# Constant lines of the key stacks for the first batch alone, its stack sent out in two parts, and first values a chunk per guard unit

## The chip, the cores and the metric

The kernel runs on one core of one Trainium2 chip. The metric is the device time in microseconds (us); lower is better. The kernel is one long program: four transformer layers, one after the other.

## The reference, cut to what matters

The input x is [8 batches, 256 tokens, 128]. Layers 0, 1 and 3 add a cross-attention of each batch to 1601 context rows (ctx_1024), with 16 heads of width 8:

```
q, k, v = split_heads(layernorm(x) @ Wq.T + bq), split_heads(ctx @ Wk.T + bk), split_heads(ctx @ Wv.T + bv)
scores = (einsum('bhqd,bhkd->bhqk', q, k) * tau + delta[:, None, None, :]) / sqrt(8)
x = x + einsum('bhqk,bhkd->bhqd', softmax(scores), v) @ Wo.T + bo
```

delta is [8, 1601]: one line for each batch, the same for all heads and in all three layers. Layer 2 is a local attention. Each attention is followed by a feed-forward part (a quantised one in layer 0, experts in the others). The change touches the setup and the three cross-attentions.

## The kernel before

**The key stacks.** `key_stacks` is a tensor in device memory, [8 batches, 16 heads, 32 lines, 1601 keys] in float32. Of the 32 lines of a head, 24 are the key's 8 elements three times (high part, low part, high part), lines 24 and 25 are the high and the low part of delta, and lines 26 to 31 are ones. The queries are laid out to match, so that one product over 32 lines gives scores with delta and the row maximum already in them. A group g of four heads is 128 lines, and is read back into the tile `kst[g]` ([128, 1601]) ahead of its use. The steps of a layer are s = 0 to 31: batch s // 4, group s % 4.

**Setup** (before the first layer). The SP queue loads x, delta, the identity and tau; sends nine small transfers of the query biases from device memory to device memory (L235), and three of zeros from a tile of 32 partitions (L239); then six transfers of ones for all 8 batches (L241, 128 lines of 6.4 KB each, from `ones_line` with 128 partitions), then the delta lines (L244): high and low, each for 8 batches x 16 heads, where each of 8 partitions is read 16 times. VectorE makes the ones, and the high and low parts of delta once all loads have landed (L253, L255). The engines meet at the end of the setup, SP clears semaphores, and layer 0's block begins.

**Layer 0's start.** SP issues loads: wk, bk, ctxT (the context of batch 0, 800 KB), wq_in, bq, wv, wo, bv, bo (L529 to L539). TensorE makes the keys of batch 0 out of ctxT (L666), four products of 512 keys; ScalarE moves them to `kfull` (L824); GpSimd makes `khigh` and `klow` (L937, L939); SP writes them to `key_stacks` in three transfers of 128 partitions (L518) and, when those have landed and `rows_out` says that all constant lines have, fills kst[0] to kst[3] (L526). In parallel, VectorE and ScalarE compute the layer norm (L320 to L335), TensorE turns it (L384), and the first queries follow.

**The guard phase.** For each step the maximum of each row of scores is found first, from 16 guard units: a unit is two products over 32 lines each into a pair of PSUM banks (L715), which VectorE reduces (L576). There are two pairs, so unit k waits for the reduction of unit k-2. For step 0 of a layer nothing else runs yet but the values: the values of batch 0 are 13 chunks of 128 keys (L669), made in four groups V0 to V3 (4, 4, 4 and 1 chunks) behind guard units 3, 6, 9 and 12. Then the maxima are joined (L585), turned (L702) and added to the queries (L593), and the scores of step 0 begin. From there on guards of the next steps (from period 5 of step s those of step s+2), scores, exponentials and values are interleaved in an order written out by hand, and each batch's keys and stack are made a batch ahead. SP's order for it is: the context of batch b+1; `write_stacks(b + 1)`; `fill_stack(b + 1, 0)`, and so on. The stacks of layers 1 and 3 for batch 0 are written by the attention before them.

Of the kernel before, what the change touches and what calls it, by code (L numbers as in the profile page):

```python
# [15 lines left out]
F32 = mybir.dt.float32  # L16
# [100 lines left out]
FIRST_VALUES = {3: "V0", 6: "V1", 9: "V2", 12: "V3"}  # L117
# [8 lines left out]
def rings(first_keys, batches):  # L126

    score, guard = {}, {}
    for name in (*first_keys, *FIRST_QUERIES, *FIRST_VALUES.values()):  # L130
        score[-1, name] = len(score)
    for k in range(GUARDS):
        guard[0, k] = len(guard)
    guard[0, "R"] = len(guard)
    for k in range(AHEAD):
        guard[1, k] = len(guard)
    for h in (0, 1):
        score[0, h] = len(score)
    for s in range(STEPS):
        for i in range(PERIODS):  # L140
            for h in (2, 3):
                score[s, J * i + h] = len(score)
            to, first, past = guards_in(s, i)
            for k in range(first, past) if to < STEPS else ():
                guard[to, k] = len(guard)
            if i == TURN and s + 1 < STEPS:
                guard[s + 1, "R"] = len(guard)
            s2, i2 = next_scores(s, i)
            for h in (0, 1) if s2 < STEPS else ():
                score[s2, J * i2 + h] = len(score)  # L150
            for name in side_items(s, i, batches):
                score[s, name] = len(score)
            for name in late_items(s, i):
                guard[s, name] = len(guard)
    score[STEPS, "AT"] = len(score)
    for name in ("T", "WO"):
        guard[STEPS, name] = len(guard)
    return score, guard
# [6 lines left out]
def build(nc, t, out):  # L165
# [12 lines left out]
    with top:  # L178
# [10 lines left out]
        for layer in (0, 1, 3):  # L189
            m[f"bq{layer}"] = nc.dram_tensor(f"L{layer}_bq_stacks", (P, G), F32, kind="Internal").ap()  # L190
        m["rows_out"] = sem("rows_out")
        m["bq_out"] = sem("bq_out")
        rows = top.enter_context(ExitStack())
        setup(nc, t, m, stack, sem, sb, rows)
        for layer in (0, 1):
            attention(nc, t, m, stack, layer, {0: 1, 1: 3}[layer])
            if layer == 0:
                rows.close()
                quantised_ffn(nc, t, m)
            else:  # L200
                norm(nc, t, m, "L1f", False)
                experts(nc, t, m, 1)
# [4 lines left out]
        attention(nc, t, m, stack, 3, None)  # L207
# [5 lines left out]
def setup(nc, t, m, stack, sem, sb, rows):  # L213

    with ExitStack() as ctx:
# [9 lines left out]
        def _(sp):  # L225
# [4 lines left out]
            sp.dma_start(m["tau"][:, :], t["condB_tau"][None, :].to_broadcast([P, B])).then_inc(loaded, 16)  # L230
            for layer in (0, 1, 3):
                source = t[f"L{layer}_bq_rows"].rearrange("(a j e) g -> a j e g", a=3, j=J)
                place = m[f"bq{layer}"].rearrange("(j r) g -> j r g", j=J)
                for part in range(3):
                    sp.dma_start(place[:, part * DK:(part + 1) * DK, :], source[part]).then_inc(m["bq_out"], 16)  # L235
            sp.wait_ge(stepped, 2)
            for layer in (0, 1, 3):
                place = m[f"bq{layer}"].rearrange("(j r) g -> j r g", j=J)
                sp.dma_start(place[:, 3 * DK:32, :], zero[0:32, :]).then_inc(m["bq_out"], 16)  # L239
            for r in range(3 * DK + 2, 32):  # L240
                sp.dma_start(stack[:, :, r, :], ones[:, :]).then_inc(m["rows_out"], 16)  # L241
            sp.wait_ge(summed, 2)
            for r, half in ((3 * DK, high), (3 * DK + 1, low)):
                sp.dma_start(stack[:, :, r, :], half[:, None, :].bitcast(F32).to_broadcast([B, H, L])).then_inc(m["rows_out"], 16)  # L244
            sp.wait_ge(loaded, 4 * 16)

        @block.vector
        def _(dve):
# [9 lines left out]
            nc.vector.tensor_reduce(m["one_rows"][:, :], columns[:, :, 3 * DK:3 * DK + 2], axis=AX.XY, op=ALU.add)  # L258

# [163 lines left out]
def attention(nc, t, m, stack, layer, following):  # L423
# [7 lines left out]
    with ExitStack() as ctx:  # L431
# [39 lines left out]
        w_in, ctx_in, stack_out, wk_in, next_in = sem("w_in"), sem("ctx_in"), sem("stack_out"), sem("wk_in"), sem("next_in")  # L471
        kst_in = [sem(f"kst_in{g}") for g in range(G)]
# [38 lines left out]
        def _(sp):  # L511
# [3 lines left out]
            def write_stacks(b):  # L515
                sp.wait_ge(klow_ready, split(b))
                for part, half in enumerate((khigh, klow, khigh)):
                    sp.dma_start(stack[b % B, :, part * DK:(part + 1) * DK, :], half[:, :].bitcast(F32)).then_inc(stack_out, 16)  # L518

            def fill_stack(b, g):  # L520
                if split(b):
                    sp.wait_ge(stack_out, 48 * split(b))
                sp.wait_ge(m["rows_out"], ROWS_OUT)
# [27 lines left out]
            load_context(1)  # L551
            for b in range(B - 1):
# [90 lines left out]
        def _(pe):  # L643
# [10 lines left out]
            def keys_or_values(name, b, n):  # L654
                ps = score_bank(n)
                c = int(name[1])
                if c == 0 and (name[0] == "K" or not own_keys):
# [12 lines left out]
                last.then_inc(score_filled, 1)  # L670

# [91 lines left out]
            for k in range(GUARDS):  # L763
                guard(0, k)
                if k in FIRST_VALUES:
                    keys_or_values(FIRST_VALUES[k], 0, SCORE_RING[-1, FIRST_VALUES[k]])
# [46 lines left out]
        def _(act):  # L813
# [62 lines left out]
            for name in FIRST_VALUES.values():  # L876
# [1114 lines left out]
```

## Time and profile before

| | us |
|---|---|
| median of 3 runs | 3003.35 (3001.93 to 3016.29) |
| profiled execution, its own time | 3010.35 |
| its span (first to last instruction) | 3008.6 |
| TensorE busy | 2606.3 (87%) |
| VectorE busy | 2239.2 (74%) |
| ScalarE busy | 1982.8 (66%) |

The page divides the span into 40 slices of 75 us. All times in rows are counted from the span's start. A group of instructions in the timeline has its start, its busy time, and behind it in brackets how long the engine had been idle and what ended that. SPq rows are DMA issues: their time is what the issue took on the queue and not the transfer.

### The profile page before, as it was taken

Reading aid. Unit: us, or ns where it says so; the run is one execution under the profiler, and the core shown is the slowest. Engines: PE = TensorE matmul, PEld = TensorE weight load, DVE = VectorE, ACT = ScalarE, POOL = GpSimd, SP = SyncE. Lnnn points to the kernel's source line nnn. Section 1 sums busy time; section 2 is a strip of 40 time slices with the busy share of each in tenths; the row PEclk is TensorE's granted clock in tenths of the full one; section 3 lists DMA queues with packets and bytes.
Section 4 is the critical chain, followed back from the end, with each engine's and each line's share of the span. In section 5 each row is a group of like instructions: output and inputs, shape, how many; then the busy total and the mean of one; then the engine's idle time right before and its main releaser. Section 6 shows DMA issues by size and latency. Waiting matters only on the chain. (4 is left out here: it accounts for less than half of the span.)

```text
span 3008.6 us, 59425 instructions
## 1 busy us (share of the span) xinstructions
PE 2606.3 (87%) x22335; PEld 1450.1 (48%) x22338; DVE 2239.2 (74%) x3236; ACT 1982.8 (66%) x4003; POOL 670.7 (22%) x621
## 2 busy tenths in 40 slices
PE   0799999997499999999679996568799999997498
PEld 0444444443244444444356775445444444443376
DVE  2688888884778888888466666457788888884687
ACT  1488888886458888888544554335588888876355
POOL 1322222220232222222042110224422222210222
PEclk9699999997579999999679998759699999997699
DMA  5322222220122222222020000000222222210100
GB/s 131 122 90 88 84 85 88 89 85 12 62 68 89 89 89 89 89 84 72 12 65 11 1 1 5 15 22 4 102 89 89 88 84 81 85 63 2 43 1 14
DMA packets 43342, 186.51 MB, mean 62 GB/s; under 512 B 7292, under 2 KB 14204, under 8 KB 43060
## 3 DMA queue, kind: packets, MB, share of 16 engines
q1 hardware_dynamic: 42548, 181.70, 18.4%
q8 instruction: 177, 2.90, 0.4%
q0 software_dynamic: 512, 1.05, 0.1%
q14 instruction: 105, 0.86, 0.1%
HBM read 116.11 MB, written 66.63 MB: 61 GB/s over the span
## 5 line engine op out<-in xcount | busy, mean ns | idle before, releaser
L576 DVE TENSOR_REDUCE L_partmax<-L_guard 128x2 f32<-128x804 f32 x1536 | 1471.8, 993 | 261.9 <-PE L_guard L715 237.5
L866 ACT ACTIVATE L_probs<-L_score 128x512 f32<-128x512 f32 (+1 forms) x2688 | 1365.2, 566 | 304.7 <-PE L_score L730 293.2
L748 PE MATMUL L_o_ps<-L_probs,L_vx 128*32 128x256 f32 (+1 forms) x9984 | 821.7, 402 | 3.2 <-issue 3.1
L730 PE MATMUL L_score<-L_qs,L_kst 32*128 32x256 f32 (+1 forms) x4992 | 751.5, 336 | 2.9 <-ACT L_probs L866 2.6
L715 PE MATMUL L_guard<-L_kst,L_qg 32*128 32x402 f32 x3072 | 697.8, 457 | 44.6 <-DMA L_kst<-key_stacks 17.9
L730 PEld LDWEIGHTS L_score<-L_qs,L_kst 32*128 32x128 f32 (+1 forms) x4992 | 466.4, 184 | 461.4 <-ACT L_probs L866 214.1
L715 PEld LDWEIGHTS L_guard<-L_kst,L_qg 32*128 32x128 f32 x3072 | 290.6, 188 | 182.3 <-issue 107.6
L1535 ACT ACTIVATE e_gated<-e_g_ps 128x512 f32<-128x512 f32 x224 | 134.0, 598 | 264.4 <-PE e_g_ps L1447 264.1
L748 PEld LDWEIGHTS L_o_ps<-L_probs,L_vx 128*32 128x32 f32 (+1 forms) x9984 | 200.4, 109 | 204.6 <-issue 96.8
L1602 DVE TENSOR_TENSOR e_hid<-e_gated,e_l_ps 128x512 f32<-128x512 f32 x224 | 153.9, 687 | 153.2 <-PE e_l_ps L1447 145.2
L925 POOL CAST L_tqh<-L_tq 128x256 fp32r<-128x256 f32 x96 | 38.2, 398 | 1008.3 <-ACT L_tq L844 1007.9
L1588 DVE TENSOR_TENSOR e_hid_low<-e_hid,e_hid_high 128x512 fp32r<-128x512 f32 x224 | 221.6, 989 | 15.4 <-ACT e_hid_high L1521 15.1
L1561 POOL TENSOR_TENSOR e_xc_low<-e_xc,e_xc_high 128x512 fp32r<-128x512 f32 x96 | 126.4, 1316 | 380.9 <-ACT e_xc_high L1515 380.1
L912 POOL TENSOR_TENSOR L_vx<-L_vc,L_bv 128x416 f32<-128x416 f32 x96 | 101.6, 1069 | 275.1 <-PE L_o_ps L748 164.6
L666 PE MATMUL L_score<-L_ctxT,L_wk 128*128 128x512 f32 x192 | 98.2, 598 | 60.2 <-DMA L_ctxT<-in_ctxT 60.2
L1521 ACT ACTIVATE e_hid_high<-e_hid 128x512 fp32r<-128x512 f32 x224 | 139.3, 622 | 1.9 <-DVE e_hid L1602 1.9
L1445 PE MATMUL e_y_ps<-e_hid_high,e_w_high 128*128 128x512 f32 x224 | 102.2, 456 | 31.5 <-DVE e_hid_low L1588 31.1
L1387 POOL TENSOR_TENSOR e_w_low<-e_w_stage,e_w_high 128x1536 fp32r<-128x1536 f32 (+2 forms) x24 | 50.4, 2100 | 312.3 <-ACT e_w_high L1383 311.6
L669 PE MATMUL L_score<-L_wv,L_ctxT 128*128 128x128 f32 (+1 forms) x624 | 102.8, 308 | 0.0
L669 PEld LDWEIGHTS L_score<-L_wv,L_ctxT 128*128 128x128 f32 (+1 forms) x624 | 81.9, 203 | 29.6 <-issue 21.4
L1445 PE MATMUL e_l_ps<-e_xc_high,e_w_high 128*128 128x512 f32 x224 | 93.5, 417 | 2.9 <-POOL e_xc_low L1561 2.9
L824 ACT ACTIVATE L_kfull<-L_score,L_bk 128x512 f32<-128x512 f32 x96 | 57.7, 602 | 56.3 <-PE L_score L666 56.0
(311 smaller groups left out, 2832.2 us busy)
## 6 DMA issues: line engine op xcount, KB each, us to landing
L_kst<-key_stacks SPq DMA_DIRECT2D x96, 800.5 KB, 4.4
key_stacks<-L_khigh SPq DMA_DIRECT2D x48, 800.5 KB, 6.7
L_ctxT<-in_ctxT SPq DMA_DIRECT2D x26, 800.5 KB, 4.4
key_stacks<-L_klow SPq DMA_DIRECT2D x24, 800.5 KB, 7.6
e_w_stage<-in_L_experts SPq DMA_DIRECT2D x8, 768.0 KB, 4.3
key_stacks<-ones_line SPq DMA_DIRECT2D x6, 800.5 KB
e_w_stage<-in_L_experts SPq DMA_DIRECT2D x8, 384.0 KB, 4.7
e_w_stage<-in_L_experts SPq DMA_DIRECT2D x8, 192.0 KB, 3.8
```

The lines of the kernel that those rows point to most:

```text
L576: nc.vector.tensor_reduce(partmax[:, q, 2 * half:2 * half + 2, run], bank(n)[:, :].rearrange("p (a w) -> p a w", a=2)[:, :, 0:RUN], axis=A ...
L669: last = nc.tensor.matmul(ps[0:chunk_rows(chunk), i * P:(i + 1) * P], ctxT[:, keys(chunk)], wv[:, :], start=True, stop=True)
L715: last = nc.tensor.matmul(ps[:, 512 * a:512 * a + RUN], qg[s % 2][rows, q * P:(q + 1) * P], kst[g][rows, RUNS[run]:RUNS[run] + RUN], start ...
L730: done = nc.tensor.matmul(ps[0:chunk_rows(c), (c - 2 * i) * S:(c - 2 * i + 1) * S], kst[s % G][rows, keys(c)], qs[s % 2][rows, :], start=T ...
L748: last = nc.tensor.matmul(o_ps[32 * j:32 * j + 32, 0:S], vx[0:rows, g * J + j, c, :], probs[place][0:rows, c % 2, :], start=c == 0, stop=c ...
L866: nc.scalar.activation(probs[unit % PROBS][0:rows, :, :].rearrange("p c q -> p (c q)")[:, 0:wide], score_ps[n % SBANKS][0:rows, 0:wide], A ...
L1445: nc.tensor.matmul(out, w[0], x[0], start=start, stop=False)
L1521: nc.scalar.activation(hid_high[v % BUFS][:, :], hid[v % 2][:, :], ACT.Copy).then_inc(hid_high_ready, 1)
L1535: nc.scalar.activation(gated[v % 2][:, :], g_ps[v % 2][:, :], ACT.Silu).then_inc(silu_done, 1)
L1561: nc.gpsimd.tensor_tensor(xc_low[e % BUFS][:, :], xc[e % 2][:, :], xc_high[e % BUFS][:, :].bitcast(F32), ALU.subtract).then_inc(xc_low_rea ...
L1588: nc.vector.tensor_tensor(hid_low[v % BUFS][:, :], hid[v % 2][:, :], hid_high[v % BUFS][:, :].bitcast(F32), ALU.subtract).then_inc(hid_low ...
L1602: nc.vector.tensor_tensor(hid[v % 2][:, :], gated[v % 2][:, :], l_ps[v % 2][:, :], ALU.mult).then_inc(hid_ready, 1)
```

## The change

1. The setup's SP queue writes the constant lines of batch 0 only: six transfers of ones (16 lines each, from partitions 0 to 15) and two of delta (16 lines each, all read from partition 0). They count on a new semaphore `first_rows_out`. A new function `later_rows` writes those of batches 1 to 7; in layer 0 SP calls it right after it has issued the context of batch 1.
2. The query biases' twelve small transfers go from SP's queue to ScalarE's.
3. The stack of batch 0 is written in six transfers: the first four heads (partitions 0 to 31) on the semaphore `first_out`, then the other twelve. kst[0] waits for the first three alone.
4. In all three cross-attentions the 13 chunks of the first values are made one behind each of guard units 0 to 12, and no longer in four groups. V0 of a later batch no longer waits for the context, which K0 has waited for.

```diff
@@ setup
+            sp.wait_ge(stepped, 2)
+            for r in range(3 * DK + 2, 32):
+                sp.dma_start(stack[0, :, r, :], ones[0:H, :]).then_inc(m["first_rows_out"], 16)
+            sp.wait_ge(summed, 2)
+            for r, half in ((3 * DK, high), (3 * DK + 1, low)):
+                sp.dma_start(stack[0:1, :, r, :], half[0:1, None, :].bitcast(F32).to_broadcast([1, H, L])).then_inc(m["first_rows_out"], 16)
+            sp.wait_ge(loaded, 4 * 16)
+
+        @block.scalar
+        def _(act):
...
-                    sp.dma_start(place[:, part * DK:(part + 1) * DK, :], source[part]).then_inc(m["bq_out"], 16)
-            sp.wait_ge(stepped, 2)
+                    act.dma_start(place[:, part * DK:(part + 1) * DK, :], source[part]).then_inc(m["bq_out"], 16)
+            act.wait_ge(stepped, 1)
...
-                sp.dma_start(place[:, 3 * DK:32, :], zero[0:32, :]).then_inc(m["bq_out"], 16)
-            for r in range(3 * DK + 2, 32):
-                sp.dma_start(stack[:, :, r, :], ones[:, :]).then_inc(m["rows_out"], 16)
-            sp.wait_ge(summed, 2)
-            for r, half in ((3 * DK, high), (3 * DK + 1, low)):
-                sp.dma_start(stack[:, :, r, :], half[:, None, :].bitcast(F32).to_broadcast([B, H, L])).then_inc(m["rows_out"], 16)
-            sp.wait_ge(loaded, 4 * 16)
+                act.dma_start(place[:, 3 * DK:32, :], zero[0:32, :]).then_inc(m["bq_out"], 16)
...
+def later_rows(sp, m, stack, ones, high, low):
+    for r, half in ((3 * DK, high), (3 * DK + 1, low)):
+        sp.dma_start(stack[1:B, :, r, :], half[1:B, None, :].bitcast(F32).to_broadcast([B - 1, H, L])).then_inc(m["rows_out"], 16)
+    for r in range(3 * DK + 2, 32):
+        sp.dma_start(stack[1:B, :, r, :], ones[0:(B - 1) * H, :]).then_inc(m["rows_out"], 16)
@@ attention, SP
             def write_stacks(b):
                 sp.wait_ge(klow_ready, split(b))
+                if b == 0:
+                    for part, half in enumerate((khigh, klow, khigh)):
+                        sp.dma_start(stack[0, 0:J, part * DK:(part + 1) * DK, :], half[0:ROWS, :].bitcast(F32)).then_inc(first_out, 16)
+                rest = J if b == 0 else 0
                 for part, half in enumerate((khigh, klow, khigh)):
-                    sp.dma_start(stack[b % B, :, part * DK:(part + 1) * DK, :], half[:, :].bitcast(F32)).then_inc(stack_out, 16)
+                    sp.dma_start(stack[b % B, rest:H, part * DK:(part + 1) * DK, :], half[rest * DK:P, :].bitcast(F32)).then_inc(stack_out, 16)
...
             load_context(1)
+            if own_keys:
+                later_rows(sp, m, stack, *fixed)
@@ attention, TensorE
             for k in range(GUARDS):
                 guard(0, k)
-                if k in FIRST_VALUES:
-                    keys_or_values(FIRST_VALUES[k], 0, SCORE_RING[-1, FIRST_VALUES[k]])
+                if k < KC:
+                    first_value(k)
```

`first_value(chunk)` makes one chunk's product; chunks 0 to 3 go to V0's bank, and so on, and the last chunk of a bank counts it as filled.

## Rows read from the trace of the kernel before

**Rows 1.** The page: TensorE's granted clock in tenths, by 40 slices.

```profile
PEclk9699999997579999999679998759699999997699
```

**Rows 2.** Timeline of the first 90 us, TensorE, VectorE, ScalarE and GpSimd.

```profile
9.69 1.82 DVE L255 TENSOR_TENSOR delta_low<-delta,delta_high 8x1601 fp32r<-8x1601 f32 x1
...
32.64 0.96 DVE L335 TENSOR_TENSOR L_norm_xn<-L_norm_xn,L_norm_stat 128x768 f32<-128x768 f32 x1
...
60.20 4.83 PE L666 MATMUL L_score<-L_ctxT,L_wk 128*128 128x512 f32 x8 [60.20 <-DMA L_ctxT<-in_ctxT]
...
61.76 0.76 POOL L946 COPY L_wq<-L_wq_in 128x128 f32<-128x128 f32 x3 [37.74 <-DMA L_bo<-in_L_xcond_bo]
...
67.48 3.56 POOL L939 TENSOR_TENSOR L_klow<-L_kfull,L_khigh 128x1601 fp32r<-128x1601 f32 x1
```

**Rows 3.** The same timeline, DMA issues of SP.

```profile
19.49 1.40 SPq L244 DMA_DIRECT2D key_stacks<-delta_low  x1
22.07 0.34 SPq L529 DMA_DIRECT2D L_wk<-in_L_WkT  x1
...
23.73 2.44 SPq L513 DMA_DIRECT2D L_ctxT<-in_ctxT  x1
...
71.06 0.61 SPq L518 DMA_DIRECT2D key_stacks<-L_khigh  x1
...
81.04 2.07 SPq L526 DMA_DIRECT2D L_kst<-key_stacks  x4
```

**Rows 4.** Windows: the last two figures are the DMA share and GB/s.

```profile
28.00:56.00 28.00, 0.00 (x0) 0.00 (x0) 4.25 (x14) 1.54 (x3) 0.00 (x0) 1.00 0.54 68
```

**Rows 5.** Packets of 13 to 20 us, while ones are written.

```profile
DMA packets 498, 2.77 MB, mean 395 GB/s; under 512 B 66, under 2 KB 66, under 8 KB 498
...
q1 hardware_dynamic: 498, 2.77, 97.2%
```

**Rows 6.** Packets of 33 to 40 us, while delta lines are written.

```profile
DMA packets 128, 0.36 MB, mean 51 GB/s; under 512 B 72, under 2 KB 72, under 8 KB 128
...
q1 hardware_dynamic: 128, 0.36, 49.5%
```

**Rows 7.** Packets of 12.2 to 12.7 us, one transfer of zeros (L239).

```profile
DMA packets 36, 0.00 MB, mean 1 GB/s; under 512 B 36, under 2 KB 36, under 8 KB 36
```

**Rows 8.** Timeline of layer 0's guard phase, the first groups and the last value chunk.

```profile
85.59 0.71 PE L715 MATMUL L_guard<-L_kst,L_qg 32*128 32x402 f32 x4 [17.94 <-DMA L_kst<-key_stacks]
...
88.35 0.70 PE L715 MATMUL L_guard<-L_kst,L_qg 32*128 32x402 f32 x2 [0.20 <-DVE L_partmax L576]
...
88.98 2.08 PE L669 MATMUL L_score<-L_wv,L_ctxT 128*128 128x128 f32 x8
...
91.73 2.80 DVE L576 TENSOR_REDUCE L_partmax<-L_guard 128x2 f32<-128x804 f32 x3 [1.63 <-PE L_guard L715]
...
102.28 0.69 PE L669 MATMUL L_score<-L_wv,L_ctxT 128*65 128x128 f32 x2
...
102.90 1.25 PE L715 MATMUL L_guard<-L_kst,L_qg 32*128 32x402 f32 x4
...
106.48 0.19 DVE L585 TENSOR_REDUCE nm<-L_partmax 128x8 f32<-128x32 f32 x1
```

**Rows 9.** Windows: layer 1's guard phase and layer 0's step 0 (third last figure: clock).

```profile
826.00:847.80 21.80, 14.39 (x58) 9.02 (x58) 15.07 (x17) 3.35 (x5) 11.61 (x10) 0.56 0.18 63
...
106.50:122.60 16.10, 15.10 (x84) 6.69 (x88) 9.86 (x12) 7.89 (x14) 5.51 (x3) 0.52 0.01 4
```

**Rows 10.** Timeline: SP's context and stack of batch 1.

```profile
103.00 0.33 SPq L513 DMA_DIRECT2D L_ctxT<-in_ctxT  x1
135.54 0.53 SPq L518 DMA_DIRECT2D key_stacks<-L_khigh  x1
...
146.95 5.27 SPq L526 DMA_DIRECT2D L_kst<-key_stacks  x2
```

**Rows 11.** Timeline: the join in period 5 of step 2.

```profile
167.65 0.19 DVE L585 TENSOR_REDUCE nm<-L_partmax 128x8 f32<-128x32 f32 x1
```

More of the change, by code:

```diff
@@ L116 @@
 FIRST_KEYS, FIRST_QUERIES = ["K0", "K1", "K2", "K3"], ["Q0", "Q1"]
-FIRST_VALUES = {3: "V0", 6: "V1", 9: "V2", 12: "V3"}
+FIRST_VALUES = ["V0", "V1", "V2", "V3"]
 def next_scores(s, i):
@@ L129, in rings @@
     score, guard = {}, {}
-    for name in (*first_keys, *FIRST_QUERIES, *FIRST_VALUES.values()):
+    for name in (*first_keys, *FIRST_QUERIES, *FIRST_VALUES):
         score[-1, name] = len(score)
@@ L190, in build @@
             m[f"bq{layer}"] = nc.dram_tensor(f"L{layer}_bq_stacks", (P, G), F32, kind="Internal").ap()
+        m["first_rows_out"] = sem("first_rows_out")
         m["rows_out"] = sem("rows_out")
@@ L193, in build @@
         rows = top.enter_context(ExitStack())
-        setup(nc, t, m, stack, sem, sb, rows)
+        fixed = setup(nc, t, m, stack, sem, sb, rows)
         for layer in (0, 1):
-            attention(nc, t, m, stack, layer, {0: 1, 1: 3}[layer])
+            attention(nc, t, m, stack, layer, {0: 1, 1: 3}[layer], fixed)
             if layer == 0:
@@ L206, in build @@
         experts(nc, t, m, 2)
-        attention(nc, t, m, stack, 3, None)
+        attention(nc, t, m, stack, 3, None, fixed)
         norm(nc, t, m, "L3f", True)
@@ L258, in _ @@
             nc.vector.tensor_reduce(m["one_rows"][:, :], columns[:, :, 3 * DK:3 * DK + 2], axis=AX.XY, op=ALU.add)
+    return ones, high, low
+def later_rows(sp, m, stack, ones, high, low):
[3 more added lines that the diff above has]
+        sp.dma_start(stack[1:B, :, r, :], ones[0:(B - 1) * H, :]).then_inc(m["rows_out"], 16)
 def clear(nc, sems):
@@ L420, in _, with attention @@
             parts.tensor(pe)
-def attention(nc, t, m, stack, layer, following):
+def attention(nc, t, m, stack, layer, following, fixed):
     tag = f"L{layer}"
@@ L516, in write_stacks @@
                 sp.wait_ge(klow_ready, split(b))
+                if b == 0:
+                    for part, half in enumerate((khigh, klow, khigh)):
+                        sp.dma_start(stack[0, 0:J, part * DK:(part + 1) * DK, :], half[0:ROWS, :].bitcast(F32)).then_inc(first_out, 16)
+                rest = J if b == 0 else 0
                 for part, half in enumerate((khigh, klow, khigh)):
-                    sp.dma_start(stack[b % B, :, part * DK:(part + 1) * DK, :], half[:, :].bitcast(F32)).then_inc(stack_out, 16)
+                    sp.dma_start(stack[b % B, rest:H, part * DK:(part + 1) * DK, :], half[rest * DK:P, :].bitcast(F32)).then_inc(stack_out, 16)
             def fill_stack(b, g):
-                if split(b):
+                if split(b) and b == g == 0:
+                    sp.wait_ge(first_out, 48)
+                elif split(b):
                     sp.wait_ge(stack_out, 48 * split(b))
-                sp.wait_ge(m["rows_out"], ROWS_OUT)
+                if b == 0:
+                    sp.wait_ge(m["first_rows_out"], ROWS_OUT)
+                else:
+                    sp.wait_ge(m["rows_out"], ROWS_OUT)
                 if b > 0:
@@ L656, in keys_or_values @@
                 c = int(name[1])
-                if c == 0 and (name[0] == "K" or not own_keys):
+                if name == "K0":
                     pe.wait_ge(ctx_in, 16 * b + 16)
@@ L670, in keys_or_values, with first_value @@
                 last.then_inc(score_filled, 1)
+            def first_value(chunk):
+                n = SCORE_RING[-1, f"V{chunk // 4}"]
+                ps = score_bank(n) if chunk % 4 == 0 else score_ps[n % SBANKS]
+                if chunk == 0:
+                    pe.wait_ge(ctx_in, 16)
+                done = nc.tensor.matmul(ps[0:chunk_rows(chunk), chunk % 4 * P:(chunk % 4 + 1) * P], ctxT[:, keys(chunk)], wv[:, :], start=True, stop=True)
+                if chunk % 4 == 3 or chunk == KC - 1:
+                    done.then_inc(score_filled, 1)
             def queries(s, n):
@@ L875, in _ @@
                 take_queries(int(name[1]), SCORE_RING[-1, name])
-            for name in FIRST_VALUES.values():
+            for name in FIRST_VALUES:
                 take_values(int(name[1]), 0, SCORE_RING[-1, name])
```

1 line of the change is left out of this document (added).

## The prediction, made before the changed kernel was run

> **What bounds the kernel now.** I read the page first (the clock line, [rows 1]), then the timeline of the first 130 us engine by engine and queue by queue [rows 2, 3], because every edit but the last acts there; then what the DMA engines did in it [rows 4 to 7]; then the guard phases [rows 8, 9]; last what the moved lines could meet in batch 0 [rows 10, 11]. From layer 0's first scores on, the kernel is TensorE and VectorE work without gaps worth naming, so I expect time gained ahead of the first score to reach the end one for one.
>
> The reader should see that TensorE's first product starts at 60.20 and waited for ctxT alone [rows 2]. ctxT was issued at 23.73 [rows 3], so it took 36.4 us to land, where the same load issued at 103.00 takes 4.4. What stood ahead of it are the constant lines. The ones go fast: 2.77 MB in 7 us at 97% share [rows 5], that is 7 x 16 x 0.972 / 432 lines = 0.25 us of an engine for a line of 6404 bytes. The delta lines don't: from 28 to 56 us the share is 0.54 and the rate 68 GB/s, other small loads included [rows 4]; in 33 to 40 us 0.36 MB, 56 lines, took 7 x 16 x 0.495 = 55 us of engines [rows 6], so 0.99 us a line, four times as long, on 8 engines of 16. After ctxT comes a fixed chain: keys, kfull, khigh, klow, ending at 71.04 (10.84 us after ctxT) [rows 2]; SP writes at 71.06 and can load kst[0] only at 81.04 [rows 3]; the first guard product starts at 85.59 [rows 8], 14.5 us after klow. The guard phase then takes 85.59 to 106.45 [rows 8].
>
> **Edit 1 and 2, the setup.** Now SP writes ones from 4.8 us on (its four loads are issued by then): six issues of 0.45 to 1.1, done before 11.51, when the low half of delta is ready [rows 2]. Two more issues at about 0.6 (0.35 to 1.4, [rows 3]) end at 12.7, where before SP was done at 20.89. Meeting and clearing took 20.89 to 22.07 [rows 3], so layer 0's block starts at 13.9, 8.2 us earlier. ScalarE issues twelve small transfers at some 0.6 us each, 7.4 us from 0.8 on: done at 8.3, beside the loads, with nothing queued behind them. The norm ended at 33.60 [rows 2], so now at 25.4.
>
> When does ctxT land? Between an issue and its first packet lie 2 us (the zeros were issued at 10.38 and moved at 12.3, [rows 7]). Delta's two transfers start at 13.5 and hold 32 lines, all from partition 0. The cost of many engines on one partition is not in the trace. A line of ones also comes from one partition, in 0.25 us, so one partition gives 26 GB/s. The lower bound is two lines for each of 16 engines at 0.99, 2 us; the upper is 32 lines one behind the other at 0.99, 32 us. I take 32 x 0.25 = 8 us: in the delta transfer 8 partitions gave 8 lines in 0.99 us, 2 per 0.25 us, so sets of partitions share one line's rate, and a single partition still has that of its set. Delta ends at 21.5, wk and bk (0.2), ctxT with 8 lines per engine (2.0) and 0.5 to land: 24.2. That is 60.2 - 24.2 = 36.0 us earlier (42 with the lower bound, 12 with the upper). 
> The other loads of layer 0 were issued at 4.8 us each, while delta lines stood ahead in the queue; without that each takes 0.47 as in layer 1, and bo lands near 26, ahead of kfull (29.9). GpSimd's queue stays as it is: its wq copies waited for bo until 61.76 [rows 2] and had 2.2 us to do before kfull; that still fits. klow is ready at 24.2 + 10.84 = 35.0.
>
> **Edit 3, the stack in two parts.** It removes the wait of kst[0] for 12 of 16 heads, and adds three issues (0.6 each). How many engines move a transfer? The zeros came from 32 partitions into a place with 4 outer blocks, 32 packets, and left 36 [rows 7]: four small ones more, a completion for each of 4 engines. Delta, 8 outer blocks, ran on 8 [rows 4]. The first part has just the zeros' form: 32 partitions into 4 heads x 8 lines. So I take 4 engines: 96 lines, 24 each, 6.0 us. Started at 35.9 (71.06 to 72.0 before), ended at 41.9, landed a us later as before: kst[0] is issued at 43.0. But the rest (12 heads, 12 engines, 24 lines each) stands on the same four engines, until 47.9; kst[0]'s 8 lines there end at 49.9, landed 50.4. That is 15.4 us behind klow where before it was 14.5: **the split costs 0.9 us** instead of saving. With 16 engines for both parts kst[0] would be through at 36 + 6 + 2 + 0.5 = 44.5, so 6 us better. At the 0.33 us a line that the stack's write took over its 8.0 us it is 4 us worse. The Trainium skill (DMA: Bandwidth & Descriptors, the section on why a DMA increments its semaphore by 16) says that the engine count is the largest number up to 16 that divides the outermost sizes of both sides; by it 4 and 12 engines come out, where an even spread over 16 would give the 44.5.
>
> **Edit 4, values between the guards.** Before, a group of four chunks (2.01 us from 88.98 to the next guard at 90.99) left VectorE idle for 1.63 us, three times [rows 8], at half clock in all three layers (0.50, 0.56 in layer 1, [rows 9]). VectorE's floor is 16 x 0.93 = 14.8 us plus the start; the phase took 20.9. Now TensorE sets the pace: guard to value 0.63 (88.35 to 88.98), a lone chunk to the next guard 0.62 (102.28 to 102.90) [rows 8]. Guard 12 is at 15.0, guard 13 at 16.25, its reduction ends 1.74 later, two more at 0.93: 19.9, gain 1.0. At a quarter of a group's 2.01 for a chunk it is 18.3, gain 2.5. I take 1.3 per layer, nearer the lone chunk, since each chunk is now a lone one: 3.9 for three layers. The lost overlap is in it: units 0 and 1 ran side by side in 0.71 [rows 8], and now have a chunk between them.
>
> **later_rows.** At no cost, hidden under step 0 to 2: counted from the context issue, delta's 32 lines on each of 7 engines at 0.99 (31.7) start at 4.3, 42 ones lines per engine take 10.5, so done at 46.5; the stack of batch 1, issued at 32.5 [rows 10], lies behind them and lands at 53.5 (before 43.9), kst[0] at 58. The first guard of step 4, which needs it, comes with the join at 167.65 [rows 11], 64.6 after the context issue. Slack 16 becomes 6.6; were that cover gone, each us more would cost one.
>
> **Sum:** 36.0 - 0.9 + 3.9 = 39.0 us. The profiled execution's span of 3008.6 becomes 2969.6; that execution took 3010.35, 7 us over the median of the runs shown, so from the median 3003.35 I get **2964**. The clock adds noise: from 106.5 to 122.6 it was 0.52 [rows 9], and this step took 23.8 us (join to join) instead of 19. If it rises 5 us sooner or later in each layer, that is 1.7 us each.
>
> **Rivals.**
> - First part spread over 16 engines (an even spread; against it the 36 packets of [rows 7]): 6 us better, 2958. 10%.
> - Reading one partition keeps 0.99 us a line, one behind the other: ctxT 24 us later, 2988. For it: nobody reads a single partition in this trace; against it the ones' 0.25. 7%.
> - The moved lines run on fewer engines: 7 for the ones as well (96 lines each, 24 us instead of 10.5) makes kst[0] of batch 1 late by 13.5 - 6.6 = 7 us, 2971. For it: 7 outer blocks; against it: the ones for 8 batches used all 16 [rows 5]. 10%. If all 896 lines went to one engine (7 has no other divisor than 1 and itself), that engine would be busy for 896 x 0.25 = 224 us, 130 over what the gain and the slack cover: about 3095, slower. It decides from 86 us on the busiest engine. 2%.
> - ctxT isn't what holds layer 0's start, and the gain ends at the norm's shift of 8.2 plus 3: 2992. Against it: 60.2 us of waiting with the norm done at 33.6 [rows 2]. 3%.
>
> My forecast with its own spread (2955 to 2974) has 68%. The range, 2950 to 2980, holds it and the first and third rival, with the stack's slow bound (-4). Faster by over 0.5% (15 us, about what a measurement here can tell from no change) is all but the last two: 0.95, with 0.02 for within and 0.03 for slower.
>
> **What would show it.** ctxT's wait ends near 24 us; klow near 35; kst[0]'s first product near 50, with the DMA share low (4 engines) at the end of it; value chunks and guards at 1.25 us a unit, VectorE idle 0.3 between reductions; no wait of L715 for kst in batch 1; steps of 19 us as before. It is wrong if the one-partition read is slow, or if the start's clock falls under the keys (4.83 us for them would be 8.3).

## The result, and where the time went

| | us |
|---|---|
| kernel before, median of 9 runs | 3012.20 (2999.13 to 3018.15) |
| changed kernel, median of 9 runs | 2990.87 (2977.99 to 3002.28) |
| ratio | 0.9928, 95% interval 0.9900 to 0.9955 |
| span of the profiled execution | 2991.9 (before 3008.6) |

The change makes the kernel faster by 21.3 us in the medians (16.7 in the two profiled spans); I had forecast 39, and a range that ends at 2980. Of the 26.5 us between the forecast (3003.35 - 39.0 = 2964.35) and 2990.87, 8.9 are the base: I started from the median of three runs, 3003.35, and that of nine is 3012.20. The other 17.7 are gain that did not come. Both kernels' runs scatter by some 20 us, the changed kernel's in step with the clock granted over the run: the changed kernel's four runs at 0.900 to 0.902 took 2978 to 2981, its five at 0.891 to 0.895 took 2991 to 3002, and the profiled one (2993.72) is of these five. So single times carry less than positions in the trace, and below I read gains mostly from the joins (the VectorE instruction that closes a step's maxima, 96 of them), each against the same one before.

Timeline of the changed kernel, first 75 us, what answers to [rows 2, 3, 8]:

```profile
11.76 0.63 SPq L237 DMA_DIRECT2D key_stacks<-delta_high  x1
12.43 0.59 SPq L237 DMA_DIRECT2D key_stacks<-delta_low  x1
14.08 0.35 SPq L555 DMA_DIRECT2D L_wk<-in_L_WkT  x1
...
23.44 5.81 PE L694 MATMUL L_score<-L_ctxT,L_wk 128*128 128x512 f32 x8 [23.44 <-DMA L_ctxT<-in_ctxT]
...
31.53 3.55 POOL L978 TENSOR_TENSOR L_klow<-L_kfull,L_khigh 128x1601 fp32r<-128x1601 f32 x1
...
35.11 0.72 SPq L536 DMA_DIRECT2D key_stacks<-L_khigh  x1
...
43.28 7.91 SPq L552 DMA_DIRECT2D L_kst<-key_stacks  x4
...
52.08 0.70 PE L754 MATMUL L_guard<-L_kst,L_qg 32*128 32x402 f32 x2 [20.18 <-DMA L_kst<-key_stacks]
52.71 0.80 PE L707 MATMUL L_score<-L_wv,L_ctxT 128*128 128x128 f32 x2
...
53.44 0.70 PE L754 MATMUL L_guard<-L_kst,L_qg 32*128 32x402 f32 x2
...
54.18 1.00 DVE L604 TENSOR_REDUCE L_partmax<-L_guard 128x2 f32<-128x804 f32 x1 [0.29 <-PE L_guard L754]
...
73.15 0.19 DVE L613 TENSOR_REDUCE nm<-L_partmax 128x8 f32<-128x32 f32 x1
```

The setup goes as forecast: the block starts at 14.08, ctxT ends its wait at 23.44 (forecast 24.2), klow ends at 35.08 (35.0). From there on it falls behind: the first guard product is at 52.08 (50.4), 17.0 us after klow where before it was 14.5; and the guard phase takes 21.07 (52.08 to 73.15) where before it took 20.9 [rows 8]. A unit (guard and chunk) is 1.36 us (52.08 to 53.44). The first join is 33.3 us ahead of the kernel before; the next three, past a clock that rose earlier, 35.1.

Timeline of the changed kernel, SP's queue during batch 0, what answers to [rows 10]:

```profile
69.67 0.33 SPq L530 DMA_DIRECT2D L_ctxT<-in_ctxT  x1
70.05 0.84 SPq L272 DMA_DIRECT2D key_stacks<-delta_high  x1
70.93 0.78 SPq L272 DMA_DIRECT2D key_stacks<-delta_low  x1
71.75 34.50 SPq L274 DMA_DIRECT2D key_stacks<-ones_line  x6
106.30 3.31 SPq L539 DMA_DIRECT2D key_stacks<-L_khigh  x1
...
131.61 0.83 SPq L552 DMA_DIRECT2D L_kst<-key_stacks  x2
```

And the same kernel at join 3 and 4, TensorE and VectorE:

```profile
132.17 0.80 PE L769 MATMUL L_score<-L_qs,L_kst 32*128 32x256 f32 x4
136.04 0.70 PE L754 MATMUL L_guard<-L_kst,L_qg 32*128 32x402 f32 x2 [3.06 <-DMA L_kst<-key_stacks]
136.67 1.08 PE L787 MATMUL L_o_ps<-L_probs,L_vx 128*32 128x256 f32 x8
...
132.55 0.19 DVE L613 TENSOR_REDUCE nm<-L_partmax 128x8 f32<-128x32 f32 x1
...
160.35 0.19 DVE L613 TENSOR_REDUCE nm<-L_partmax 128x8 f32<-128x32 f32 x1
```

Join 4 in the kernel before:

```profile
186.24 0.19 DVE L585 TENSOR_REDUCE nm<-L_partmax 128x8 f32<-128x32 f32 x1
```

Here the other large piece goes. SP stands 34.5 us in the issues of the ones; batch 1's stack is issued at 106.30 and has landed at 131.61, 61.9 us after the context's issue and not 53.5. TensorE stands still for 3.06 us before the first guard of step 4. Of these, 1.8 are the 8.4 us of lateness less the slack of 6.6; the rest comes because steps 0 to 3 ran quicker and the stack was due earlier (TensorE was there 63.3 us after the context's issue, and not 64.6). Join 3 was 35.1 us ahead (167.65 in [rows 11], 132.55 now), join 4 is 25.9 ahead (186.24 before, 160.35 now): 9.2 us lost in one step. Three of them are the wait. The others are TensorE's clock, as the windows say (columns as in [rows 4]; the third last is the clock), first the changed kernel, then the kernel before over the same 40 us:

```profile
130.00:170.00 40.00, 36.92 (x320) 15.78 (x320) 26.59 (x33) 25.91 (x53) 6.21 (x7) 0.79 0.29 104
```

```profile
130.00:170.00 40.00, 39.89 (x444) 20.65 (x444) 34.95 (x46) 33.37 (x69) 11.34 (x10) 1.00 0.36 114
```

At a clock of 0.5 in part of the window and 1.0 in the rest, 0.79 means 17 us at the lower of its two levels (1.2 GHz). The eight value products took 1.08 us at 136.67, 0.64 before the wait. After join 4 the lead stays at 25.9 to the end of layer 0, 24.5 from layer 1's start to join 94, and 16.7 at the end: the last 8 us are lost behind join 94, where the clock falls more than once in both kernels (its mean is 0.80 over the changed kernel's last 293 us, 0.82 over the last 286 before). The other runs say that this is scatter and no effect of the change. Three of the ten lose 7 to 8 us there as well, among them the kernel before with nothing but delta's layout changed (a lead of 22.8 us at join 94, 15.9 at the end); the other seven lose 1 us at most.

### The profile page after: what moved, and what is told of

Its sections match the earlier page's. It is cut to its first block and busy times, and to the rows that moved or that the text cites. A ratio compares the mean times of both kernels' runs of the same rounds, so it can differ in the third digit from the quotient of the medians.

```text
span 2991.9 us, 59426 instructions
## 1 busy us (share of the span) xinstructions
PE 2633.8 (88%) x22335; PEld 1461.2 (49%) x22338; DVE 2242.9 (75%) x3236; ACT 1982.0 (66%) x4003; POOL 671.3 (22%) x621
## 5 line engine op out<-in xcount | busy, mean ns | idle before, releaser
L787 PE MATMUL L_o_ps<-L_probs,L_vx 128*32 128x256 f32 (+1 forms) x9984 | 830.4, 406 | 3.1 <-issue 3.1
L754 PE MATMUL L_guard<-L_kst,L_qg 32*128 32x402 f32 x3072 | 709.8, 461 | 36.0 <-DMA L_kst<-key_stacks 23.2
L1426 POOL TENSOR_TENSOR e_w_low<-e_w_stage,e_w_high 128x1536 fp32r<-128x1536 f32 (+2 forms) x24 | 50.4, 2099 | 320.5 <-ACT e_w_high L1422 319.7
L873 ACT ACTIVATE L_vc<-L_score 128x512 f32<-128x512 f32 x72 | 43.9, 609 | 80.3 <-PE L_score L707 68.3
L629 DVE RECIPROCAL L_rcp<-L_guard 128x8 f32<-128x8 f32 x96 | 19.9, 207 | 101.7 <-PE L_guard L734 101.7
L1484 PE MATMUL e_g_ps<-e_x_high,e_w_high 128*128 128x512 f32 x224 | 93.8, 419 | 0.0
```

The costliest lines, as they stand in the source:

```text
L754: last = nc.tensor.matmul(ps[:, 512 * a:512 * a + RUN], qg[s % 2][rows, q * P:(q + 1) * P], kst[g][rows, RUNS[run]:RUNS[run] + RUN], start ...
L787: last = nc.tensor.matmul(o_ps[32 * j:32 * j + 32, 0:S], vx[0:rows, g * J + j, c, :], probs[place][0:rows, c % 2, :], start=c == 0, stop=c ...
L1484: nc.tensor.matmul(out, w[0], x[0], start=start, stop=False)
```

## The experiments

Each is the changed kernel with one edit, unless it says otherwise. Its profile is compared join by join. "The wait" is that of TensorE for kst ahead of step 4's guards, "the loss" is what the lead shrinks by between joins 3 and 4.

**One write for batch 0's stack.**

```diff
-                if b == 0:
-                    for part, half in enumerate((khigh, klow, khigh)):
-                        sp.dma_start(stack[0, 0:J, ...], half[0:ROWS, :]...).then_inc(first_out, 16)
-                rest = J if b == 0 else 0
+                rest = 0
...
-                if split(b) and b == g == 0:
-                    sp.wait_ge(first_out, 48)
```

> The changed kernel with edit 3 alone undone: batch 0's stack goes out in three transfers of 128 partitions, and kst[0] waits for all of them. Theory A (the first part runs on four engines, and kst[0]'s own lines then stand behind the rest there): the first guard product comes 14.5 us after klow, as in the kernel before, where the changed kernel has 17.0 (52.1 - 35.1); so near 49.6, and the first join (73.15 in the changed kernel) near 70.7. Rival B (the parts spread evenly over the engines and the split saves time): the first guard product comes later than 52.1, near 57, 6 us after what the split gives. The loss of 9.2 us between joins 3 and 4 stays under both, as later_rows is as it was.

```profile
49.77 0.70 PE L749 MATMUL L_guard<-L_kst,L_qg 32*128 32x402 f32 x2 [17.90 <-DMA L_kst<-key_stacks]
```

klow ends at 35.21, so it is 14.6 us behind klow: theory A. The two parts cost 2.4 us. The first join comes at 70.83. The wait before step 4 is 1.4 us instead of 3.1, as batch 1's stack is earlier by 2.8, and the loss there shrinks to 5.3 us, where I had expected it to stay at 9.2. One execution: 2972.5.

**Values in groups again.**

```diff
-                if k < KC:
-                    first_value(k)
+                if k in VALUES_AFTER:      # 3: V0, 6: V1, 9: V2, 12: V3
+                    keys_or_values(VALUES_AFTER[k], 0, SCORE_RING[-1, VALUES_AFTER[k]])
...
-                if name == "K0":
+                if c == 0 and (name[0] == "K" or not own_keys):
                     pe.wait_ge(ctx_in, 16 * b + 16)
```

> The changed kernel with edit 4 alone undone: the first values in four groups again. The changed kernel's guard phase takes 21.1 us (52.08 to 73.15) at 1.36 us a unit, the kernel before's 20.9. Theory A (at half clock the lone chunk costs TensorE what VectorE's three pauses cost before): the phase goes back to 20.9 in layer 0 and 20.6 in layer 1, so nothing is won or lost by edit 4, within 0.5 us a layer. Rival B (the 1.3 us a layer that I forecast are there, and something else in the changed kernel eats them): the phase takes 22.4.

VectorE's timeline, with the three pauses back:

```profile
53.79 3.70 DVE L605 TENSOR_REDUCE L_partmax<-L_guard 128x2 f32<-128x804 f32 x4 [21.82 <-PE L_guard L755]
59.12 2.80 DVE L605 TENSOR_REDUCE L_partmax<-L_guard 128x2 f32<-128x804 f32 x3 [1.63 <-PE L_guard L755]
...
73.87 0.19 DVE L614 TENSOR_REDUCE nm<-L_partmax 128x8 f32<-128x32 f32 x1
```

First product to join: 20.89 us, against 21.07 with single chunks. Edit 4 removes the pauses and takes 0.2 us longer. In layers 1 and 3 the changed kernel takes 21.07, and with groups it takes 20.90 and 20.88. (The kernel before took 20.64 in layer 1, but its first products ran at the higher clock there; 20.89 in layer 3.) Theory A, for the lower clock level at which all these phases ran. At the higher one there is only a hint: in one execution (one write, above), the phases of layers 1 and 3 began at it, and took 19.75 and 19.80 with single chunks. One execution: 2983.5.

**The rest of batch 0's stack behind the load of kst[0].**

```diff
             fill_stack(0, 0)
+            if own_keys:
+                write_rest(0)              # the three transfers of the other 12 heads
```

> The changed kernel, but the rest of batch 0's stack (12 heads) is issued after the load of kst[0]. Theory A (kst[0] stands behind the rest on four engines): the first part lands some 8.2 us after klow as in the changed kernel (43.3), and kst[0] 4.4 us behind it with nothing in its way, so the first guard product comes 12.6 us after klow, near 47.7, 4.4 us earlier than in the changed kernel; the first join near 68.8. Rival B (kst[0] waits for the first part's own write, or for issue): no more than 1 us earlier.

```profile
48.38 0.70 PE L760 MATMUL L_guard<-L_kst,L_qg 32*128 32x402 f32 x2 [16.36 <-DMA L_kst<-key_stacks]
```

12.97 us after klow (35.41): 4.0 less than in the changed kernel. Theory A: kst[0] stood behind the rest. Here the split does pay, 1.6 us against one write. The wait before step 4 is 1.2 us, the clock stays up, and only 1.6 us are lost there. One execution: 2972.8.

**Delta on 128 partitions.**

```diff
-            sp.dma_start(delta[:, :], t["fside_BxS2_0"]).then_inc(loaded, 16)
+            for b in range(B):
+                sp.dma_start(delta[b * H:(b + 1) * H, :], t["fside_BxS2_0"][b:b + 1, :].to_broadcast([H, L])).then_inc(loaded, 16)
...
-        sp.dma_start(stack[1:B, :, r, :], half[1:B, None, :].bitcast(F32).to_broadcast([B - 1, H, L])).then_inc(m["rows_out"], 16)
+        sp.dma_start(stack[1:B, :, r, :], half[H:P, :].bitcast(F32)).then_inc(m["rows_out"], 16)
```

> The changed kernel with delta laid out on 128 partitions, 16 copies a batch, so that its lines leave from as many partitions as the ones' do: 16 for batch 0, 112 for the others (the load of delta becomes eight transfers of 16 partitions, 800 KB instead of 50). Nothing is left out of the computation. Theory A (delta's lines are slow because they come from one or seven partitions that share one or two read paths, at 0.98 us a line, and the stack of batch 1 stands behind them on those engines): all of later_rows takes about 15 us, SP is free near 85 and writes batch 1's stack as soon as klow is ready (about 102), it lands near 112 instead of 131.6, no guard product waits for kst, the clock stays up there, and join 4 is as far ahead of the kernel before as join 3 is: the 9.2 us come back. At the start ctxT lands 2 to 4 us earlier. Rival B (the 9.2 us come from the clock falling by itself, or from the transfers' traffic beside steps 0 to 2): they stay.

SP's queue:

```profile
70.36 0.42 SPq L273 DMA_DIRECT2D key_stacks<-delta_low  x1
70.82 10.15 SPq L275 DMA_DIRECT2D key_stacks<-ones_line  x6
101.08 0.60 SPq L540 DMA_DIRECT2D key_stacks<-L_khigh  x1
...
112.62 5.14 SPq L553 DMA_DIRECT2D L_kst<-key_stacks  x2
...
```

VectorE, join 4:

```profile
151.83 0.19 DVE L614 TENSOR_REDUCE nm<-L_partmax 128x8 f32<-128x32 f32 x1
```

SP is free at 81 and batch 1's stack has landed at 112.6 instead of 131.6. No guard product of batch 1 waits; the clock from 130 to 170 is 1.00; join 4 is 34.4 us ahead of the kernel before, like join 3 (34.4). The loss is gone, and with it theory B. My 2 to 4 us at the start did not come: ctxT lands at 23.56, since the load of delta is larger and its high and low parts are ready later (its lines are issued at 16.32, in the changed kernel at 11.76). One execution: 2971.3.

**Delta's partitions spaced, in the kernel before.** Only the layout of delta in the setup of the kernel before is changed; same engines, same lines. (The tile, now of 32 partitions, is also set to zero ahead of the load.)

```diff
-            sp.dma_start(delta[:, :], t["fside_BxS2_0"]).then_inc(loaded, 16)
+            sp.dma_start(delta[0:4 * B:4, :], t["fside_BxS2_0"]).then_inc(loaded, 16)
...
-  half[:, None, :].bitcast(F32).to_broadcast([B, H, L])
+  half[0:4 * B:4, None, :].bitcast(F32).to_broadcast([B, H, L])
```

> The kernel before, with one change: delta's 8 batches stand on partitions 0, 4, 8, ..., 28 instead of 0 to 7. Still one partition and one of 8 engines for each batch, 32 lines per engine; nothing is left out. It tells apart what made a delta line cost 0.98 us. Theory A (neighbouring partitions, four together, share a read path, and four engines stood on each): now each partition has a path to itself, a line costs about 0.25 us, both transfers take 8 us instead of 32, ctxT lands near 36 instead of 60.2 and the first join comes near 83 instead of 106.5. Theory B (an engine that reads one partition over and over gets only 0.98 us a line from it): nothing changes, ctxT at 60.

```profile
37.58 2.93 PE L668 MATMUL L_score<-L_ctxT,L_wk 128*128 128x512 f32 x3 [37.58 <-DMA L_ctxT<-in_ctxT]
```

Two thirds of what the whole change gains in its best stretch (35.1 us) come with the layout of one tile of 8 partitions, with nothing moved. One execution: 2994.5.

**Ones ahead of delta in later_rows.**

```diff
+    for r in range(3 * DK + 2, 32):
+        sp.dma_start(stack[1:B, :, r, :], ones[0:(B - 1) * H, :]).then_inc(m["rows_out"], 16)
     for r, half in ((3 * DK, high), (3 * DK + 1, low)):
         ...
-    for r in range(3 * DK + 2, 32): ...
```

> The changed kernel with later_rows in the other order: the six transfers of ones ahead of the two of delta. Same lines, same engines. Counted from the issue of batch 1's context (69.7 in the changed kernel), the ones are through at 13, SP is free by 20, delta's lines end at 45 on seven engines, and batch 1's stack (klow at 32.5) stands behind them and lands near 52, so at 121 to 122 instead of 131.6, ahead of its first guard product at 132.6: no wait, the clock stays up, and the 9.2 us come back. Rival B (the lateness is the mere number of lines on the seven engines, whatever the order): it lands at 130 or later, and a wait of 1 to 3 us with a loss of 5 to 9 stays.

```profile
70.45 6.84 SPq L272 DMA_DIRECT2D key_stacks<-ones_line  x6
...
79.02 1.60 SPq L274 DMA_DIRECT2D key_stacks<-delta_low  x1
100.84 0.59 SPq L539 DMA_DIRECT2D key_stacks<-L_khigh  x1
...
128.62 0.82 SPq L552 DMA_DIRECT2D L_kst<-key_stacks  x2
```

SP is free at 80.6, and the loss is gone: no wait, clock 1.00, join 4 is 34.4 ahead (join 3: 34.7). But the stack lands 58.5 us after the context's issue and not 52: it is only just early enough, and lies between what the two theories have (52, or 60 and later). So the order saves the step, and my count of the queue is still short by 6.5 us. One execution: 2980.4.

**later_rows in two pieces.** Batch 1's constants at the old place, those of batches 2 to 7 after the issue of batch 2's context.

```diff
...
                     load_context(b + 2)
+                if own_keys and b == 0:
+                    last_rows(sp, m, stack, *fixed)    # batches 2 to 7, two delta and six ones
                 fill_stack(b + 1, 2)
```

> The changed kernel with later_rows cut in two: the constant lines of batch 1 at the old place (six transfers of 16 lines of ones, two of delta from partition 1), those of batches 2 to 7 after the context of batch 2 has been issued. Theory A (the 9.2 us are the late stack of batch 1, and nothing else of the moved lines costs anything): 14 us of transfers at the old place, batch 1's stack lands near 112, no wait at join 4; the other lines, from 133 on, take 45 us on the engines, SP is held until 168, kst[2] of batch 1 is filled then and is needed near 190: no wait. All 35 us of join 3 are kept. Rival B (lines moved beside the steps cost wherever they stand): a loss of several us appears after join 4 as well.

SP's queue and TensorE, step 4:

```profile
134.41 40.48 SPq L284 DMA_DIRECT2D key_stacks<-ones_line  x6
175.00 5.71 SPq L562 DMA_DIRECT2D L_kst<-key_stacks  x2
...
193.97 0.70 PE L766 MATMUL L_guard<-L_kst,L_qg 32*128 32x402 f32 x2 [22.88 <-DMA L_kst<-key_stacks]
```

Join 4 and 5 keep their 35.0 us, as theory A has it. Then I had misread a due time: the guards of step 6 start in period 5 of step 4, near 171, not near 190. kst[2] was issued at 175.00, when SP came out of the ones' issues, and lay behind the moved lines: TensorE stood for 22.88 us, and joins from the 6th on are 9.9 ahead instead of 35. It isn't rival B (joins 4 and 5 came with the transfers running beside them, at no cost), but it shows what a queue in front of a kst load costs when no slack is left. One execution: 3006.3.

**Both mends together**: delta on 128 partitions, and the rest of batch 0's stack behind the load of kst[0] (the two diffs above).

> The changed kernel with both mends: delta on 128 partitions (16 copies a batch), and the rest of batch 0's stack issued behind the load of kst[0]. Theory A: the two add up. ctxT lands near 23.6, klow near 34.6, the first guard product 12.9 us later at 47.5 (the changed kernel 52.1), no wait at join 4, so joins 0 to 31 are 38 to 39 us ahead of the kernel before, and the time is 39 us under it if the clock falls alike in both: 0.987 of it, 0.982 to 0.990. Rival B (the gains of the start and of batch 1 are given back later, in the clock's falls in the last layer): the joins are ahead by 38 but the time only by 20 to 25 us, 0.992.

```profile
47.69 0.70 PE L761 MATMUL L_guard<-L_kst,L_qg 32*128 32x402 f32 x2 [16.11 <-DMA L_kst<-key_stacks]
```

That is 13.0 us after klow (34.69). Joins 0 to 29 are 37.7 to 37.9 us ahead, those from layer 1 to join 93 41.7 to 42.0. Median of 4 runs 2967.04 (2963.51 to 2972.03) against 3011.98, median of 7 runs of the kernel before: ratio 0.9852, 95% interval 0.9831 to 0.9873. Theory A; it beats both kernels, by 45 us and, ratio against ratio, by 0.8% of the kernel before.

**The ones of batches 1 to 7 in the setup**, delta alone left in later_rows.

> The changed kernel, but the ones of batches 1 to 7 are written in the setup (behind batch 0's ones); later_rows writes delta's two transfers only. Nothing is left out. My count had delta's 32 lines on each of seven engines through 36 us after the issue of batch 1's context, 7 more for batch 1's stack (24 lines and landing): 43, so with delta alone ahead of it the stack should land about 43 us after that issue (it landed 61.9 after it in the changed kernel, where my count with the ones had 53.5). Theory C (the lateness beyond my count comes from the ones and the stack reading from the same partitions' path as delta's lines, so that the slowest engine gets less than its quarter): 43 to 48, most of the excess of 8.4 goes with the ones. Theory D (the excess is in delta's own transfers, an uneven share among the four engines of a path, whatever stands behind): 51 or later. ctxT lands 10 us later than in the changed kernel, and the first join near 83.

```profile
83.14 0.33 SPq L530 DMA_DIRECT2D L_ctxT<-in_ctxT  x1
...
84.39 0.78 SPq L274 DMA_DIRECT2D key_stacks<-delta_low  x1
114.79 0.59 SPq L539 DMA_DIRECT2D key_stacks<-L_khigh  x1
...
126.16 5.31 SPq L552 DMA_DIRECT2D L_kst<-key_stacks  x2
```

126.16 - 83.14 = 43.0, theory C's number. By itself it shows little: klow was ready only at 114.77, and a stack with nothing ahead of it also takes 11.4 to 11.5 us from its issue to its landing (135.54 to 146.95 in [rows 10], 101.08 to 112.62 with delta on 128 partitions), as this one did. But `rows_out`, which counts delta's transfers, gets its last completion at 119.1 in the trace, 36.0 us after the issue, as counted. So delta's own 32 us were counted rightly, and the excess comes with the ones. ctxT lands at 37.63, 14 us later than in the changed kernel and not 10, and the first join is at 86.6 and not 83, so this is no gain. One execution: 2984.5.

**The later ones read from partitions 64 to 127.**

```diff
-        sp.dma_start(stack[1:B, :, r, :], ones[0:(B - 1) * H, :]).then_inc(m["rows_out"], 16)
+        sp.dma_start(stack[1:5, :, r, :], ones[64:P, :]).then_inc(m["rows_out"], 16)
+        sp.dma_start(stack[5:B, :, r, :], ones[64:112, :]).then_inc(m["rows_out"], 16)
...
-                    sp.wait_ge(m["rows_out"], ROWS_OUT)
+                    sp.wait_ge(m["rows_out"], 16 * 14)
```

> The changed kernel, with later_rows' ones read from partitions 64 to 127 only (two transfers a line, 64 and 48 lines), far from delta's partitions 1 to 7; same number of lines on the same engines. Theory C (ones read from partitions beside delta's take the slow engines' share): delta, ones, stack are through 4 + 32 + 10.5 + 7 = 53 to 55 us after the issue of batch 1's context, batch 1's stack lands near 124, no wait at join 4, no fall of the clock. Theory D: it lands at 130 or later and the loss of 5 to 9 us stays.

It landed at 133.34, 63.4 us after the context's issue; the wait was 4.6 us, the loss 12.8. So keeping the ones away from delta's partitions did not help, but this doesn't refute theory C, because the ones themselves had become dearer: from 93 to 106 us the median packet of a line took 0.49 us here and 0.25 in the changed kernel, whose ones come from 112 partitions and not 64. The last completion of `rows_out` is at 126.9 (125.2 in the changed kernel), and the stack lands 6.4 us behind it in both, so SP's longer hold (until 119.5, where six transfers held it until 106.3) did not decide either. One execution: 2993.8.

## Why the prediction was wrong

**The first part of the path was right.** ctxT 36.8 us earlier (forecast 36.0), klow 36.0. The price that I took for the unknown, one partition read by all engines at 0.25 us a line, held within a microsecond of ctxT's landing. The trace of the changed kernel shows it directly, in its packets from 13 to 20.1 us (delta's 32 lines and what counts their ends):

```profile
DMA packets 68, 0.21 MB, mean 30 GB/s; under 512 B 19, under 2 KB 36, under 8 KB 68
...
q1 hardware_dynamic: 68, 0.21, 96.3%
```

The 32 lines move from 13.04 to 20.81 us, 16 side by side, 2.8 to 3.7 us each: 7.8 us in all, 0.24 a line (forecast 8). There was luck beside it: batch 0's ones come from 16 neighbouring partitions and took about 0.98 us a line too, which I hadn't priced; they ended at 12.72, just ahead of delta's first packet. The spaced layout shows the reason that I gave. Here the port rule of the Trainium skill (SBUF — State Buffer, Door 1: The DMA port swizzle) and the run agree: partitions 0 to 7 are two ports by it, 0, 4, ..., 28 eight, and ctxT's landing went from 60.2 to 37.6.

**Edit 3, the term -0.9: it measured -2.4** (14.6 without it, 17.0 with it). The step was right in sign and mechanism, kst[0] behind the rest on the first part's engines, and only its size was off. Of the rival that an even spread over 16 engines would gain 6 us nothing is left: besides one event at each issue, the trace has four completions for each transfer of the first part (39.1 to 43.3) and twelve for each of the rest, the last at 49.9 where I had 47.9.

**Edit 4, the term +3.9: it measured -0.2 in each of the three layers, -0.6 in all.** The step that failed is the price of a lone chunk, 0.62, taken from the one row with 65 keys [rows 8]. A chunk of 128 keys takes 0.73 between two guards (52.71 to 53.44), with the guard's 0.63 a unit of 1.36; with a last chunk of 0.62 the 13 of them are 17.5 us, and the last three reductions bring the phase to 21.1. By the forecast's own sum even 0.62 gave 1.0 us a layer; 1.3 was a choice between that and 2.5. VectorE's pauses went, TensorE's took their place.

**later_rows, "at no cost, hidden": it cost 9.2 us**, the largest miss. The forecast had the place right (batch 1's stack behind the moved lines on seven engines, a slack of 6.6) and called it a rival only in forms with fewer engines. What failed is the count of the queue ahead of the stack: 53.5 us, and 61.9 measured. Without the ones delta's part is as counted (last completion 36.0 us after the issue). The 42 ones lines on each busy engine were priced at the 0.25 us that they take when all 16 engines run alike, and with them the stack lands 18.9 us later, not 10.5. The trace narrows it down. The last completion of `rows_out` comes at 125.2 and the stack lands 6.4 us behind it, as its 24 lines should: all of the excess lies in delta's and the ones' lines. And it lies on two engines. Fourteen of the sixteen have reported all three transfers of the stack by 122.0; the last six completions, 125.5 to 131.6, are two engines' three each. From 118 us on little besides these two is at work, a share of 0.15 and 51 GB/s (the last two figures):

```profile
118.00:131.60 13.60, 13.54 (x157) 7.27 (x156) 11.99 (x17) 12.32 (x24) 2.06 (x3) 1.00 0.15 51
```

My count gave all seven engines the same pace. In fact delta's lines from partitions 1 to 7 did not share evenly: from 75 to 79 us their packets took 0.5, 1.0 and 2.0 us side by side, where those from partitions 0 to 7 took 0.98 each before. Why the slowest two then lose 8.4 us more once the ones are there is open. The order alone isn't it (6.5 us too late with ones first), and whether the ones' place beside delta's partitions is, no run here settles. SP's stay in the ones' issues, 34.5 us, I had not priced at all; it held the stack's issue until 106.30, 5.9 us past klow (100.41), but the slowest engine was busy until 125 anyway.

**And a wait of 3 us cost 9.** The clock was in the prediction as noise of some 2 us a layer, not as something that a new wait sets off. Loss between joins 3 and 4, wait, and clock from 130 to 170 us, over the runs:

| kernel | wait, us | clock | loss, us |
|---|---|---|---|
| delta on 128 partitions | none | 1.00 | 0.0 |
| ones first | none | 1.00 | 0.3 |
| rest behind kst[0] | 1.2 | 1.00 | 1.6 |
| one write | 1.4 | 0.87 | 5.3 |
| values in groups | 2.1 | 0.83 | 7.3 |
| the changed kernel | 3.1 | 0.79 | 9.2 |
| later ones from partitions 64 to 127 | 4.6 | 0.70 | 12.8 |

In the last four the clock went to its lower level at 135 us, in one write 2 us after its wait had ended, in the others while it lasted. So the rows show that the fall goes with the wait, and not that the wait's length alone decides it.

Sum, as measured to join 4: 36.8 (ctxT) - 0.8 (keys and GpSimd up to klow) - 2.4 (split) - 0.2 (guard phase) - 9.2 (batch 1) + 1.8 (a clock that rose earlier in step 0) = 26.0, which is the 25.9 of the join. The 1.8 is of the size that the prediction gave to the clock's noise (1.7). Then -1.4 to layer 1, of which 0.4 is its guard phase (0.2 of them the clock at its start), and the last layer's end.

One slip stands in the chances: the rival of 3% (2992) is a gain under 15 us and that of 2% (3095) a slower kernel, so "within" should have had 0.03 and "slower" 0.02.

## What to carry to other kernels

Before work is moved off the critical path, the queue at its new place is to be counted with the transfers' own limits, and the slack taken from the first instruction that needs what stands behind it; a slack of 7 us against a queue of 50 is none. When a transfer is slow, look first at how many partitions it reads and how close they stand: spacing eight of them, one tile's layout, gave 22.8 us, where the change that rearranged the whole setup was 35.1 ahead at best and 25.9 after batch 1's stack. And a part that was cut out to be early has to be issued alone, with the rest behind the load that waits for it.

## What the runs showed of the hardware that was not expected

- Eight partitions read by one engine each: 0.98 us for a line of 6.4 KB when they were neighbours, 0.25 when they stood four apart (ctxT 60.2 against 37.6, same engines, same lines).
- One partition read by all 16 engines: 32 lines of 6.4 KB in 7.8 us, 16 at a time, up to 3.7 us each; together 0.24 us a line.
- Seven neighbouring partitions read by seven engines shared unevenly: 0.5, 1.0 and 2.0 us a line side by side, and with delta alone in the queue the last two engines were through at 119.1 where the first were near 102.
- A queue whose transfers are slow on seven engines holds its issuer: six issues of ones took 34.5 us behind delta lines from 7 partitions, and 10.2 behind the same lines from 112 partitions.
- A standstill of 1.4 us of TensorE in the middle of dense work went with a clock of 0.5 for some 10 us, one of 3.1 with 17 us; one of 1.2 with no fall. Where the clock fell, wait and clock together cost 2.8 to 3.8 times the wait.
